# First attention of a two-layer perceiver: padded queries and value columns made by GpSimd instead of VectorE and ScalarE

## What was changed

Pool makes all padded queries and both parts of all value columns of this stage. VectorE no longer makes `qpad` and the low part of `c_pair`, ScalarE no longer makes its high part. Pool's order in a batch is: both queries of pair 0, value columns of pair 0, and then for each pair i from 1 to 7 its query 0, its query 1 and its value columns. Each query waits until all scores of the head that used the same buffer are there; each pair's value columns wait until the pair before is weighed. What the other engines wait for is unchanged.

```diff
--- before.py
+++ after.py
@@ -439,6 +439,44 @@
 
                 gp.tensor_scalar(ctx_t[:, b, MIXED, :], ctx_t[:, b, MIXED, :], m_rest[:, 0:1], None, ALU.mult
                                  ).then_inc(s.c_masked, 1)
+
+            def a_qpad(b, k, i):
+
+                gp.tensor_scalar(qpad[:, k, :, :], h_split[:, k, :, b * P:(b + 1) * P].bitcast(F32),
+                                 quarter[:, i:i + 1], None, ALU.mult).then_inc(s.qpad_ready, 1)
+
+            def a_pair(b, i):
+
+                def halves(t):
+                    return t.rearrange("p t (k d) -> p t k d", k=2)
+
+                pair = ctx_t[:, b, :, :].rearrange("p t (k n) -> p t k n", k=2)[:, :, :, i * HD:(i + 1) * HD]
+                gp.tensor_copy(halves(c_pair[:, :, 0:2 * HD]), pair).then_inc(s.c_pair_hi, 1)
+                pool.wait_ge(s.c_pair_hi, HPC * b + i + 1)
+                gp.tensor_tensor(halves(c_pair[:, :, 2 * HD:4 * HD]), pair, halves(c_pair[:, :, 0:2 * HD]).bitcast(F32),
+                                 ALU.subtract).then_inc(s.c_pair_ready, 1)
+
+            def a_next(b, i):
+                for k in range(2):
+                    pool.wait_ge(s.scores_ready, 3 * (HEADS * b + 2 * i - 2 + k) + 3)
+                    a_qpad(b, k, i)
+                pool.wait_ge(s.pv_done, HPC * b + i)
+                a_pair(b, i)
+
+            pool.wait_ge(s.split_ready, 1)
+            for b in range(B):
+                if b:
+                    pool.wait_ge(s.scores_ready, 3 * HEADS * b)
+                for k in range(2):
+                    a_qpad(b, k, 0)
+                if b == 0:
+                    pool.wait_ge(s.ctx_in0, 80)
+                else:
+                    pool.wait_ge(s.ctx_in1, 80)
+                    pool.wait_ge(s.pv_done, HPC * b)
+                a_pair(b, 0)
+                for i in range(1, HPC):
+                    a_next(b, i)
 
             def split_lo(b):
                 for g in range(NG):
@@ -1215,14 +1253,6 @@
                         sc.activation(probs[:, cols], ps[:, cols], ACT.Exp, bias=neg_max[:, k, 0:1],
                                       accum_out=row_sum[:, k, half:half + 1]).then_inc(s.probs_ready, 1)
 
-                def pair_hi(i, first):
-
-                    if not first:
-                        act.wait_ge(s.pv_done, HPC * b + i)
-                    sc.activation(c_pair[:, :, 0:2 * HD].rearrange("p t (k d) -> p t k d", k=2),
-                                  ctx_t[:, b, :, :].rearrange("p t (k n) -> p t k n", k=2)[:, :, :, bass.ds(i * HD, HD)],
-                                  ACT.Copy).then_inc(s.c_pair_hi, 1)
-
                 def a_copy_pt(u, k, step):
                     act.wait_ge(s.pt_psum, NG * u + step + 1)
                     sc.activation(aT_p_hi[:, 4 * step:4 * step + 4, k, :],
@@ -1247,11 +1277,8 @@
                             copy_sums(i - 1)
                         if nxt:
                             a_exp(u + 1, 1 - k, (1,))
-                        if k == 0 and not first:
-                            pair_hi(i, False)
 
                 a_exp(HEADS * b, 0, range(2), first=b == 0)
-                pair_hi(0, b == 0)
                 a_body(0, first=True)
                 with act.Fori(1, HPC - 1) as i:
                     a_body(i)
@@ -1545,12 +1572,6 @@
                         v.scalar_tensor_tensor(k_ms[:, b, j:j + 1], z[:, D:D + 1], 2.0, k_ms[:, b, j:j + 1],
                                                ALU.mult, ALU.add).then_inc(s.z_read, 1)
 
-                def a_qpad(k, hh):
-
-
-                    v.tensor_scalar(qpad[:, k, :, :], h_split[:, k, :, b * P:(b + 1) * P].bitcast(F32),
-                                    quarter[:, bass.ds(hh, 1)], None, ALU.mult).then_inc(s.qpad_ready, 1)
-
                 def a_max(u, k, part):
 
                     dve.wait_ge(s.scores_ready, 3 * u + part + 1)
@@ -1567,14 +1588,6 @@
                         v.tensor_reduce(neg_max[:, k, 0:1], part_max[:, k, :], X_AXIS, ALU.max,
                                         negate=True).then_inc(s.max_ready, 1)
 
-                def pair_lo(i):
-
-                    dve.wait_ge(s.c_pair_hi, HPC * b + i + 1)
-                    v.tensor_tensor(c_pair[:, :, 2 * HD:4 * HD].rearrange("p t (k d) -> p t k d", k=2),
-                                    ctx_t[:, b, :, :].rearrange("p t (k n) -> p t k n", k=2)[:, :, :, bass.ds(i * HD, HD)],
-                                    c_pair[:, :, 0:2 * HD].rearrange("p t (k d) -> p t k d", k=2).bitcast(F32),
-                                    ALU.subtract).then_inc(s.c_pair_ready, 1)
-
                 def a_copy_pt(u, k, step):
                     dve.wait_ge(s.pt_hi, NG * u + step + 1)
                     tiles = slice(4 * step, 4 * step + 4)
@@ -1593,14 +1606,10 @@
                     for k in range(2):
                         u = HEADS * b + 2 * i + k
                         nxt = not (last and k == 1)
-                        if not last:
-                            a_qpad(k, i + 1)
                         if nxt:
                             a_max(u + 1, 1 - k, 1)
                             a_max(u + 1, 1 - k, 2)
                         for step in range(NG):
-                            if k == 1 and not first and step == 2:
-                                pair_lo(i)
                             if k == 1 and not first and step == 3:
                                 dve.wait_ge(s.inv_ready, HPC * b + i)
                                 add_pair(i - 1)
@@ -1618,15 +1627,12 @@
                         if last and k == 1 and b + 1 < B:
                             build_kT(b + 1)
 
-                for k in range(2):
-                    a_qpad(k, 0)
                 for part in range(3):
                     a_max(HEADS * b, 0, part)
                 key_norms()
                 if b == 0:
                     v.tensor_tensor(sel[:].rearrange("p k d -> p (k d)"), ident[0:4 * HD, 0:2 * HD],
                                     ident[0:4 * HD, 2 * HD:4 * HD], ALU.add).then_inc(s.sel_ready, 1)
-                pair_lo(0)
                 a_max(HEADS * b + 1, 1, 0)
                 a_body(0, first=True)
                 with dve.Fori(1, HPC - 1) as i:
```

## The program it belongs to

```python
x = x + mha(layernorm(x), ctx, ctx)          # the stage of the change

def mha(q, k, v):                            # HEADS = 16, hd = 16
    qh, kh, vh = (t.reshape(B, -1, HEADS, hd).transpose(0, 2, 1, 3) for t in (q, k, v))
    scores = einsum('bhqd,bhkd->bhqk', qh, kh) / sqrt(hd)
    scores = where(causal, scores, -10000.0) # only the last 128 keys are affected
    return einsum('bhqk,bhkd->bhqd', softmax(scores), vh)
...
```

## The kernel as it stood

| | |
|---|---|
| median of 3 runs | 1087.2 us (1084.15 to 1087.78) |
| the profiled execution | 1085.36 us, span 1083.6 us, mean granted TensorE clock 0.936 |
| busy share of the span | PE 87%, DVE 57%, ACT 46%, POOL 29% |
| a steady stretch of 15 us of the stage (188 to 203 us) | PE 13.22, DVE 12.36, ACT 9.17, POOL 0.00 us busy, granted clock 1.00 |
| one steady pair: the same transposes at 168.40 and at 184.43 us | 16.03 us; PE idle in it 0.70 us before scores (released by ACT's exponential) and 1.08 us before the transposes |
| `qpad` on DVE | 32 times, mean 350 ns |
| low part of `c_pair` on DVE | 16 times, mean 681 ns |
| high part of `c_pair` on ACT | 16 times, median 628 ns |

### Profiler output for the unedited kernel

How to read it: one execution, slowest core, us unless ns; L and a number is a source line. 1 busy time by engine, 2 the same in 40 slices (tenths; PEclk the granted TensorE clock), 3 DMA queues, 4 the chain that set the end, 5 groups by cost and what they waited for, 6 DMA issues and landing times.

```text
span 1083.6 us, 18172 instructions
## 1 busy us (share of the span) xinstructions
PE 946.6 (87%) x6145; PEld 844.5 (78%) x6145; DVE 616.7 (57%) x1514; ACT 501.0 (46%) x841; POOL 315.9 (29%) x586
## 2 busy tenths in 40 slices
PE   3978998898888848577999999999999999999666
PEld 3977777696777735376999999999999999999545
DVE  4248778777887555444555454455545455455444
ACT  3434556635565423136545544554554455454132
POOL 0000000000000000042787677777777774000000
PEclk9989999999999868588999999999999999999977
DMA  5550000000000020031011101111110111100400
GB/s 163 177 194 1 1 0 0 0 1 1 0 0 0 1 78 1 2 149 55 28 32 35 44 22 44 44 31 44 34 39 27 44 40 30 29 5 15 136 1 10
DMA packets 35027, 42.14 MB, mean 39 GB/s; under 512 B 4496, under 2 KB 28848, under 8 KB 34096
## 3 DMA queue, kind: packets, MB, share of 16 engines
q1 hardware_dynamic: 30768, 32.77, 9.6%
q0 software_dynamic: 1920, 4.72, 1.4%
q10 hardware_dynamic: 2304, 4.20, 1.0%
HBM read 33.53 MB, written 8.14 MB: 38 GB/s over the span
## 4 chain that ended last, share of the span: by engine, by line
PE 77%; DVE 11%; ACT 4%; issue 4%; DMA 2%; SPq 1%; ACTq 0%; DVEq 0%
PE ps_scores L531 8%; PE ps_scores L533 8%; PE ps_scores L532 8%; PE ps_output L676 6%; PE ps_output L531 6%; PE ps_output L532 6%; PE ps_output L533 6%; PE ps_transposed L930 5%; PE ps_transposed L663 4%; PE ps_misc L841 3%; PE ps_misc L965 2%; DVE part_max L1563 2%; PE ps_transposed L827 1%; ACT probs L1215 1%; PE ps_misc L955 1%
## 5 line engine op out<-in xcount | busy, mean ns | idle before, releaser
L1360 ACT ACTIVATE pT_hi<-ps_transposed 128x512 fp32r<-128x512 f32 x128 | 69.5, 594 | 218.4 <-PE ps_transposed L930 218.4
L531 PE MATMUL ps_output<-c_hi,pT_hi 128*128 128x256 f32 x512 | 151.7, 296 | 0.0
L532 PE MATMUL ps_output<-c_hi,pT_lo 128*128 128x256 f32 x512 | 144.6, 282 | 0.0
L533 PE MATMUL ps_output<-c_lo,pT_hi 128*128 128x256 f32 x512 | 144.2, 282 | 0.0
L1228 ACT ACTIVATE aT_p_hi<-ps_transposed 128x512 fp32r<-128x512 f32 x128 | 71.5, 596 | 119.1 <-PE ps_transposed L663 118.9
L531 PE MATMUL ps_scores<-kT_hi,f_hi 128*128 128x512 f32 (+1 forms) x320 | 117.0, 366 | 1.5 <-ACT kT_hi L1331 1.5
L440 POOL TENSOR_SCALAR ctx_t<-ctx_t,m_rest 128x256 f32<-128x256 f32 x2 | 1.9, 940 | 389.7 <-ACT scaled L1270 389.6
L532 PE MATMUL ps_scores<-kT_hi,f_lo 128*128 128x512 f32 (+1 forms) x320 | 112.9, 353 | 0.0
L533 PE MATMUL ps_scores<-kT_lo,f_hi 128*128 128x512 f32 (+1 forms) x320 | 112.8, 353 | 0.0
L1581 DVE TENSOR_TENSOR aT_p_lo<-ps_transposed,aT_p_hi 128x512 fp32r<-128x512 f32 x128 | 83.6, 686 | 29.4 <-ACT aT_p_hi L1228 29.4
L531 PEld LDWEIGHTS ps_output<-c_hi,pT_hi 128*128 128x128 f32 x512 | 96.9, 189 | 0.8
(11 more groups left out here) (339 smaller groups left out, 2272.7 us busy)
## 6 DMA issues: line engine op xcount, KB each, us to landing
scratch_kw<-kst ACTq DMA_DIRECT2D x16, 256.0 KB, 3.4
kwT<-scratch_kw SPq DMA_DIRECT2D x16, 256.0 KB, 2.7
ctx_t<-in_ctx_dram SPq DMA_DIRECT2D x2, 1664.0 KB
gw<-in_L_xattn_k_w_dram SPq DMA_DIRECT2D x8, 256.0 KB, 2.9
gw<-in_L_xattn_ki_w_dram SPq DMA_DIRECT2D x8, 256.0 KB, 4.1
qw<-in_L_xattn_q_w_dram SPq DMA_DIRECT2D x1, 2048.0 KB, 8.1
r_bc<-scratch_r SPq DMA_DIRECT2D x2, 1024.0 KB, 5.9
vw<-in_L_xattn_v_w_dram SPq DMA_DIRECT2D x16, 128.0 KB, 2.3
```

Of the source, the lines that this page charges most:

```text
L531: mm(o, l_hi, r_hi, start=start, stop=False, skip_group_check=not group)
L532: mm(o, l_lo, r_hi, start=False, stop=False, skip_group_check=not group)
L533: return mm(o, l_hi, r_lo, start=False, stop=stop, skip_group_check=not group)
L1360: sc.activation(pT_hi[:, 4 * g:4 * g + 4, :], tp[:, k % 2, :].rearrange("p (t n) -> p t n", n=P), ACT.Copy).then_inc(s.d_pt_hi, 1)
```

## Expected

The prediction took TensorE to set the pace in steady pairs, with the order of Pool's program deciding the change. From 1087.2 us, 25 for the pairs less 1.5 at the edges gave 1110.7, say 1110 us, range 1100 to 1126.

## On the chip

Change in run time: +2.4%.

The kernel after takes 1112.7 us in the median (1109.5 to 1115.2, 4 runs), the kernel before 1086.6 us on the same chip; the ratio is 1.0242 with a 95% interval of 1.0204 to 1.0279. It is slower by 26 us. The profiled execution has a span of 1107.7 us against 1083.6.

What follows compares the result with a forecast made beforehand.

Steps and rivals of the forecast that it cites:

- The mechanism: Steady pairs of the first attention: TensorE waits for query 0, made on Pool behind value columns that wait for the weighing.
- the sum: Whole kernel: 1087.2 + 25 - 1.5 = 1110.7, say 1110 us.
- term for the pairs: Pairs 1 to 6 of both batches: 12 x 2.1 = 25 us lost.
- What was taken off VectorE and ScalarE buys nothing in a steady pair: Steady pairs: work removed from VectorE and ScalarE lies beside TensorE's path, so its removal buys almost nothing.
- Pool has three operations between the weighing and the query: Steady pair: copy 0.6, subtraction 1.3, query 0.9 and hand-overs 0.3 us, together 3.1 us until the scores start.
- The delay of a pair: Steady pair: transposes at 186.5 instead of 184.4 us, 2.1 us a pair, with the scores' old 0.70 us wait absorbed.
- How often: First attention: pairs 1 to 6 of both batches pay the delay, 12 times.
- The edges: Batch edges: about 2 us given back, against 0.5 us for Pool's slower first query, net 1.5 us gained.
- Without the wait for Pool: Strongest way to no loss: Pool ends before the scores ask, only the edges' gain stays, about 1085.5 us; same 0.04, faster 0.04.
- The rival, that Pool's work costs as such: First attention: Pool's slower operations or late value columns cost in whatever order; set up for the experiments, no chance given.

## Looking back

### Why the prediction was right, and where its terms were off

The main cause of the 26 us is the order of Pool's program. Pool makes query 0 of pair i+1 behind the value columns of pair i, these can't start before pair i-1 is weighed, and TensorE asked for that query 0.64 us after the end of this weighing, while Pool needed 3.09 us for the columns and the query. TensorE waited 2.2 us for Pool in each of 12 pairs, 26.5 us in all, and each pair took 1.93 us longer for it. With that one query moved ahead of the columns and all the work left on Pool the kernel took 1085.4 us, as long as before the change (ratio 0.9998, 0.9970 to 1.0026).

Forecast was a rise of 23.5 us (1087.2 to 1110.7), measured were 26. The mechanism was the one forecast; that the sum came so near is in part luck, as its term for the pairs was 2 us too large and the falling clock, about 3 us, was missing in it.

1. **What was taken off VectorE and ScalarE buys nothing in a steady pair.** It was argued from the second maximum of a pair, which started when its scores landed and not when VectorE came free. This held: with the queries alone on Pool the kernel took 1084.6 us (ratio 0.9986, 0.9961 to 1.0012), with the value columns alone 1087.3 us (1.0027, 1.0005 to 1.0050). With the one query moved ahead VectorE was as much relieved as by the change (19 us less busy than before), and a steady pair took 16.01 to 16.10 us where the clock stayed up, against 16.02 to 16.12 before.

2. **Pool has three operations between the weighing and the query.** The copy, the subtraction and the query were estimated at 0.6, 1.3 and 0.9 us from Pool operations in later stages, 3.1 us with the hand-overs between the engines. Measured: 613, 1264 and 926 ns, and 3.09 us from the last weighing matmul to the scores. The Trainium skill, "GPSIMD Engine Reference", section 3.1, has a two-input operation on Pool at 1.96 times VectorE's time, for 2048 columns. The trace here agrees roughly: 1264 against 681 ns for the same subtraction of 512 columns, 1.86 times.

3. **The delay of a pair.** Forecast were 2.1 us, of which the old 0.70 us wait for the exponential was already taken off; a pair grew from 16.03 to 17.96 us, 1.93 us. 12 x 1.93 is 23.2 us, the forecast term was 25. The excess lies in what follows the wait: from the scores to the transposes 5.5 us were estimated and 5.41 measured, and the rest is rounding. The delay is nearly as long as the new wait (2.2 us) though an old wait of 0.70 us was swallowed, because the scores of both halves now come together and the wide maximum of 1.22 us lies ahead of the second one. By that the wait before the transposes grew from 1.08 to 1.52 us, and 2.21 - 0.70 + 0.44 is 1.95 us.

4. **How often.** Pairs 1 to 6 of both batches, 12 times, as forecast: pair 0 has its next query made without a weighing ahead of it, and the last pair has no next one.

5. **The edges.** Forecast was a net gain of 1.5 us: about 2 us back at the edges of the batches, 0.5 us lost to Pool's slower first query. Between the batches 1.5 us came back. TensorE had waited 1.0 us there for a query from VectorE, and with the queries alone on Pool, which makes them ahead, this wait was gone too and the gap 1.2 us shorter (41.47 against 42.64 us); with the value columns alone on Pool it was 0.3 us shorter (42.37). In the first batch, from the first scores to the first reciprocal of the row sums, only 0.28 us came back (32.31 to 32.03). At the very start Pool's first query delayed the scores by 0.65 us (1.88 instead of 1.23 us from the start of VectorE's subtraction ahead of it to the first scores). The net of the three is 1.1 us. Without the wait for Pool the forecast was about 1085.5 us (1087.2 - 1.5 is 1085.7), and the kernel with the one query moved ahead took 1085.4.

6. **What the sum left out: TensorE's clock.** It wasn't in the sum. In 4 of the 12 pairs the granted clock fell from 2.4 to 1.2 GHz for about 3.4 us soon after the wait, which made those pairs 1.0 to 1.15 us longer, 4.3 us in all. One such fall in the kernel before had lengthened its pair by 0.8 us, and probably the last pair behind it by some 0.7 us, as with the one query moved ahead each fall lengthened two neighbouring pairs. So the net is about 3 us of the 24 us of span. With Pool's low part made twice, each wait 1.3 us longer, it fell in 9 of 12 pairs, and the kernel took 1135.3 us, 22.6 us more than the changed kernel, where 12 x 1.3 us is 16. The mean granted clock of its four runs was 0.921 to 0.929, that of the changed kernel's four 0.932 to 0.936.

The rival, that Pool's work costs as such, fell with the kernel in which only the one query was moved. Nor did Pool slow VectorE in this stage. Two of VectorE's subtractions from PSUM, made while Pool worked on the columns and queries, took 1.29 us together, as did the same two with Pool idle in the kernel before. With the one query moved ahead, the wide maximum ran partly beside Pool's query and took 1.22 us, as before the change. The Trainium skill, "SBUF — State Buffer", section "Who interferes with whom", says that a VectorE instruction with at most one SBUF input, outside the two-port modes, does not contend with GpSimd; these two operations are of that kind, and the trace agrees.

### What to carry to other kernels

Work that moves to an idle engine is judged by the place that it gets in that engine's program, not by its share of busy time: each piece inherits the waits of all pieces ahead of it. For each piece write down when its inputs are there and when it is wanted, and order the program by the second; here the scores that free the query's buffer had ended 13.9 us before Pool began the query (174.94 and 188.81 us), and the columns ahead of it were wanted only some 10 us after they were done (170.88 and 180.57 us in the pair before). A new wait is priced not by its length but by the distance between two marks of the loop (16.03 to 17.96 us), since it swallows old waits and lines up work that had overlapped.

### What the runs showed of the hardware that was not expected

The granted clock of TensorE falls in this stage even without a longer wait. With the one query moved ahead of the columns, TensorE's waits in a pair are those of the kernel before, here 0.69 and 1.08 us. Still the clock fell there in one place of each batch (0.89 over 16 us), to half for about 3.4 us. It fell in one of the 12 steady pairs of the kernel before, and in none with the queries alone on Pool. With longer idle times of TensorE it fell more often, in 4 and 9 of 12 pairs at waits of 2.2 and 3.55 us, but the same wait of 2.2 us was followed by a fall in some pairs and not in others. These counts are from one profiled execution of each kernel. What picks the pairs isn't settled by these runs.
